# First k tables sent to all row blocks by TensorE through PSUM, and one region of SBUF for the tiles, 8 pairs larger, with every other tile taken backwards in its k phases

## The diff under test

The first k piece (layer 0, first tile) is built once, spread over the partitions as for DRAM, from eight loads shared by two DMA-issuing engines. TensorE multiplies it by a 0/1 matrix, four matmuls, which puts the table parts for steps 0 and 1 into PSUM on all partitions; VectorE spreads step 0 from there, and ScalarE copies step 1 into its table. The direct build of the first table by VectorE and GpSimd, and the table read of step 1, are gone. The order of the first loads differs. The two tile buffers become one region of 2 x 64 + 8 pairs; the tiles sit 8 pairs off, and every other tile is taken from its last chunk to its first in phase 0 of odd tiles and in phase 3 of even ones. Two chunks of the next tile are loaded before phase 3 begins, stores follow without a lag, and phase 0 asks for a store two chunks older. Small tables are laid into parts of the region that are free at the start.

```diff
-DEPTHS = {"dve": 4, "pool": 3}
-WARMUPS = 28
+DEPTHS = {"dve": 3, "pool": 3}
+WARMUPS = 20
 PARTS = 2
-LAG = 3
-AHEAD = 3
-LENT = 59
+EXTRA = 8
+AHEAD = 5
+LENT = 57
...
+    SENT_STEPS = 2
+    X_AT = (0, PAIRS + EXTRA)
+    Y_AT = (PAIRS, EXTRA)
+    AHEAD_CHUNKS = EXTRA // GROUP_PAIRS
+    def falling(tile, p):
+        return PHASES[p][0] == "k" and (tile + (p > 0)) % 2 == 1 and (tile, p) != (len(TILES) - 1, len(PHASES) - 1)
+    def chunk(tile, p, b):
+        return GROUPS - 1 - b if falling(tile, p) else b
+    def in_order(step, slots):
+        if falling(*STEPS[step][:2]):
+            return range(STEP_GROUPS - slots.stop, STEP_GROUPS - slots.start)
+        return slots
     def chunks_of(step):
         if step == 0:
-            return [("dve", range(0, 1)), ("act", range(1, 2)), ("dve", range(2, 3)), ("act", range(3, 4))]
+            return [("dve", range(slot, slot + 1)) for slot in range(STEP_GROUPS)]
         tile, p, _ = STEPS[step - 1]
         if p % 2 == 0:
-            return [("dve", range(0, 2)), ("dve", range(2, 4))]
+            return [("dve", in_order(step, slots)) for slots in (range(0, 2), range(2, 4))]
+        chunks = [("act", range(0, 2)), ("pool", range(2, 3)), ("dve", range(3, 4))]
         if tile < BLOCKS:
-            return [("act", range(0, 3)), ("dve", range(3, 4))]
-        return [("act", range(0, 2)), ("pool", range(2, 3)), ("dve", range(3, 4))]
+            chunks = [("act", range(0, 3)), ("dve", range(3, 4))]
+        return [(b, in_order(step, slots)) for b, slots in chunks]
...
-        tiles_sb = [sb(f"tile{h}", [P, PAIRS, SIDE, SB]) for h in range(2)]
+        region = sb("tile", [P, 2 * PAIRS + EXTRA, SIDE, SB])
...
+        to_all, first_factors, ident, warm = lend(PAIRS + LENT, E * P, PIECE * FACTORS, P, 1)
+        *late_factors, dve_diag, pieces = lend(2 * PAIRS, *[PIECE * FACTORS] * 2, PIECE * M, 2 * PIECE * M)
+        diags = {"dve": dve_diag.rearrange("p (r n) -> p r n", n=M), "pool": pool_diag}
...
+        third = prod[:, SLOTS - 1, :, :].rearrange("p j t -> p (j t)")
+        half_table, bank = PIECE * M, GROUP * P // 2
+        sent_to = [idle[:, :half_table], third[:, :half_table],
+                   third[:, bank:bank + half_table], third[:, bank + half_table:bank + 2 * half_table]]
...
-                eng.wait_ge(built["dve" if slots[-1] * GROUP < late.start else "pool"], 1)
+                eng.wait_ge(sent, slots[-1] * GROUP // PIECE + 1)
+            elif step < SENT_STEPS:
+                eng.wait_ge(sent_copied, step)
...
             kind, layer = PHASES[p]
-            buf = tiles_sb[(tile + 1 - layer) % 2]
+            first = (Y_AT, X_AT)[layer][tile % 2]
             if kind == "k":
-                return buf[:, b * GROUP_PAIRS:(b + 1) * GROUP_PAIRS, :, :]
-            return buf[:, :, b * GROUP:(b + 1) * GROUP, :]
+                first += chunk(tile, p, b) * GROUP_PAIRS
+                return region[:, first:first + GROUP_PAIRS, :, :]
...
-            load_factors(sp, "dve", 0)
-            load_first_x(0)
+            load_factors(sp, "dve", 0, range(E // 2))
+            for c in range(3):
+                load_first_x(c)
             load_factors(sp, "pool", 0)
-            load_first_x(1)
             sp.dma_start(base_sb[:, :, :], base.rearrange("l p n -> p l n")).then_inc(base_loaded, 16)
-            load_first_x(2)
+            save(0)
+            load_first_x(3)
+            load_first_x(4)
+            load_columns(2)
+            load_first_x(5)
+            load_columns(3)
             load_factors(sp, "pool", 1)
-            load_first_x(3)
-            save(0)
-            load_first_x(4)
-            load_columns(1)
-            load_first_x(5)
-            load_columns(2)
-            load_factors(sp, "pool", 2)
-            load_first_x(6)
-            load_columns(3)
-            load_first_x(7)
-            for c in range(8, GROUPS):
+            for c in range(6, GROUPS):
                 load_first_x(c)
-                if c % 2:
-                    load_factors(sp, "pool", (c + 1) // 2 - 2)
+                if c in (9, 12):
+                    load_factors(sp, "pool", c // 3 - 1)
+            for i in range(4, 7):
+                load_factors(sp, "pool", i)
+            load_factors(sp, "dve", 1)
             load_factors(sp, "dve", 2)
-            load_factors(sp, "dve", 3)
-            for i in range(7, 1 + 2 * LAYERS * ROUNDS):
+            for i in range(7, 2 * LAYERS * ROUNDS):
                 load_factors(sp, "pool", i)
             save(1)
             for i in range(K_SLOTS // 2, K_SLOTS):
                 load_columns(i)
-            load_factors(sp, "dve", 4)
+            load_factors(sp, "dve", 3)
...
+                if p == 2 and r == ROUNDS - 1 and tile + 1 < len(TILES):
+                    for b in range(AHEAD_CHUNKS):
+                        if tile:
+                            sp.wait_ge(stored[GROUPS - 1 - b], tile * 16)
+                        load_x(tile + 1, b)
                 if p == 3:
-                    for c in range(r * STEP_GROUPS, (r + 1) * STEP_GROUPS):
-                        if tile + 1 == len(TILES):
-                            store(tile, c)
-                            continue
-                        sp.wait_ge(multiplied, group(tile, p, c) + 1)
-                        load_x(tile + 1, c)
-                        if c >= LAG:
-                            store(tile, c - LAG)
-                    if r == ROUNDS - 1 and tile + 1 < len(TILES):
-                        for c in range(GROUPS - LAG, GROUPS):
-                            store(tile, c)
+                    for b in range(r * STEP_GROUPS, (r + 1) * STEP_GROUPS):
+                        if tile + 1 < len(TILES) and b + AHEAD_CHUNKS < GROUPS:
+                            sp.wait_ge(multiplied, group(tile, p, b) + 1)
+                            load_x(tile + 1, b + AHEAD_CHUNKS)
+                        store(tile, b)
...
+            dve.tensor_copy(to_all.rearrange("p (s e) -> p s e", e=E),
+                            ident[:, :].rearrange("p (s o) -> p s o", o=1).broadcast_to([P, P, E])
+                            ).then_inc(to_all_ready, 1)
             make(dve, "dve", 0)
-            spread(0, at=0)
-            make(dve, "dve", 1)
-            spread(0, at=2)
+            spread(0)
...
-                if p == 0 and tile:
-                    act.wait_ge(stored[b], tile * 16)
+                if p == 0 and tile and b >= AHEAD_CHUNKS:
+                    act.wait_ge(stored[b - AHEAD_CHUNKS], tile * 16)
                 if group(tile, p, b) == LENT // GROUP_PAIRS:
-                    act.wait_ge(built["dve"], 2)
+                    act.wait_ge(built["dve"], 1)
+                    act.wait_ge(sent, SENT_STEPS * 2)
...
-            load_factors(act, "dve", 1)
+            load_factors(act, "dve", 0, range(E // 2, E))
             act.wait_ge(masks_ready, 4)
             act.activation(warm[:, :], same_e[:, :1], ACT.Copy).then_inc(warmed, 1)
             act.wait_ge(warmed, 1)
-            spread(0)
+            act.wait_ge(sent, SENT_STEPS * 2)
+            act.activation(k_table[:, 1, :, :].rearrange("p r n -> p (r n)"), third[:, bank:bank + 2 * half_table], ACT.Copy
+                           ).then_inc(sent_copied, 1)
...
+            def send(step):
+                if step == 0:
+                    pe.wait_ge(to_all_ready, 1)
+                    pe.wait_ge(*built_by("dve", "piece", (0, 0)))
+                for half in range(2):
+                    share = step * 2 + half
+                    pe.matmul(sent_to[share], to_all[:, share * P:(share + 1) * P],
+                              pieces[:, 0, :, :].rearrange("p r n -> p (r n)"),
+                              start=True, stop=True).then_inc(sent, 1)
+            send(0)
...
+                    slot = in_order(step, range(s, s + 1))[0]
+                    if s in [in_order(step, slots)[0] for _, slots in chunks_of(step)]:
...
+                    if g == 1:
+                        send(1)
+                    if g == SLOTS - 1:
+                        pe.wait_ge(*filled_by(0, STEP_GROUPS - 1))
+                        pe.wait_ge(sent_copied, 1)
                     for j in range(GROUP):
-                        at = b * GROUP + j
+                        at = chunk(tile, p, b) * GROUP + j
```

More of the change, by code:

```diff
@@ L1 @@
+import itertools
 from contextlib import ExitStack
@@ L100, in build, with lend @@
         base_sb = sb("base_sb", [P, LAYERS, M])
-        warm = sb("warm", [P, 1])
-        late_factors = sb("dve_factors", [P, 2, PIECE, FACTORS])
         pool_factors = sb("pool_factors", [P, DEPTHS["pool"], PIECE, FACTORS])
-        diags = {b: sb(f"{b}_diag", [P, PIECE, M]) for b in items}
+        pool_diag = sb("pool_diag", [P, PIECE, M])
+        def lend(first, *sizes):
+            room = region[:, first:, :, :].rearrange("p a t w -> p (a t w)")
+            ends = list(itertools.accumulate(sizes))
```

(103 more changed lines are left out.)

24 lines of the change are left out of this document (9 added, 15 removed).

## The program it belongs to

```python
wI = w + jnp.eye(16)
ret = jnp.einsum('BGMTS,GMN->BGNTS', x, wI)
hq = jnp.einsum('BGMTS,BTGIM->BGITS', x, qw1)
ret = ret + jnp.einsum('BGITS,BTGIM->BGMTS', hq, qw2)
hk = jnp.einsum('BGMTS,BSGIM->BGITS', x, kw1)
ret = ret + jnp.einsum('BGITS,BSGIM->BGMTS', hk, kw2)
ret = ret + x * qdd[row] + x * kdd[column]
```

## The kernel as it stood

| what | value |
|---|---|
| time, median of 2 runs | 520.01 us (519.9 to 520.12) |
| the profiled execution's own time | 514.46 us |
| its span on the slowest core (core 4) | 512.7 us, cores 496.1 to 512.7 us |
| TensorE matrix instructions, 4096 | 475.3 us busy, idle before them 22.8 us |
| VectorE, ScalarE, GpSimd busy | 349.2, 301.1, 156.7 us |
| DMA, sum and rate over the span | 87.32 MB, 170 GB/s |
| DMA rate in the slices of the three tile turns | mostly 302 to 324 GB/s |
| one GpSimd table of 16 rows (means of its five instructions) | 649 + 1067 + 754 + 779 + 738 ns |
| sizes of one load | x chunk 512 KB, factors 280 KB, k table half 128 KB read |

### Profiler output for the unedited kernel

How to read it: one execution, slowest core, us unless ns; L and a number is a source line. 1 busy time by engine, 2 the same in 40 slices (tenths; PEclk the granted TensorE clock), 3 DMA queues, 4 the chain that set the end, 5 groups by cost and what they waited for, 6 DMA issues and landing times.

```text
span 512.7 us, 9952 instructions; the slowest of 8 cores (496.1 to 512.7 us)
## 1 busy us (share of the span) xinstructions
PE 483.2 (94%) x4152; PEld 479.4 (94%) x4152; DVE 349.2 (68%) x253; ACT 301.1 (59%) x394; POOL 156.7 (31%) x185
## 2 busy tenths in 40 slices
PE   7588899999999699999999979999999989999996
PEld 7588899999999599999999979999999979999995
DVE  3385378978795158973888528884679618896485
ACT  3424795559934399457965467355853549445840
POOL 2327699900000069999200012101130012100310
PEclk9879999999999989999999989999999989999998
DMA  7799722337999953433999990000699990000298
GB/s 170 201 253 263 158 68 69 92 85 167 302 310 313 289 155 102 116 108 75 263 310 305 318 255 2 1 1 1 174 312 315 324 271 2 2 1 1 89 300 268
DMA packets 88748, 87.32 MB, mean 170 GB/s; under 512 B 10624, under 2 KB 84608, under 8 KB 88704
## 3 DMA queue, kind: packets, MB, share of 16 engines
q1 hardware_dynamic: 87552, 86.40, 60.5%
q10 hardware_dynamic: 1152, 0.29, 0.3%
HBM read 52.59 MB, written 34.08 MB: 169 GB/s over the span
## 4 chain that ended last, share of the span: by engine, by line
PE 77%; DMA 14%; ACT 3%; SPq 2%; ACTq 1%; issue 1%; DVE 1%
PE prod L520 77%; DMA out_tiles<-tile 6%; DMA tile<-x_tiles 6%; ACT ring L475 2%; DMA tile<-k_factors 1%; ACTq L293 1%; DMA columns<-pieces 1%; SPq L305 1%; ACT tile L484 1%; SPq L334 0%; SPq L311 0%; DVE dve_diag L202 0%; DVE tile L429 0%; DVE tile L204 0%; SPq L281 0%
## 5 line engine op out<-in xcount | busy, mean ns | idle before, releaser
L520 PE MATMUL prod<-tile,ring 128*128 128x128 f32 x4096 | 475.3, 277 | 22.8 <-ACT tile L484 9.0
L520 PEld LDWEIGHTS prod<-tile,ring 128*128 128x128 f32 x4096 | 471.5, 191 | 26.5 <-ACT tile L484 10.1
L484 ACT ACTIVATE tile<-prod 128x1024 f32<-128x1024 f32 x128 | 131.0, 1024 | 164.7 <-PE prod L520 131.7
L433 DVE TENSOR_TENSOR tile<-prod,tile 128x1024 f32<-128x1024 f32 x125 | 152.9, 1223 | 103.9 <-PE prod L520 100.4
L422 DVE TENSOR_TENSOR ring<-k_table,mask 128x2048 f32<-128x2048 f32 (+1 forms) x49 | 92.5, 1911 | 24.2 <-PE prod L520 14.4
L422 DVE TENSOR_TENSOR ring<-q_table,mask 128x2048 f32<-128x2048 f32 (+1 forms) x48 | 91.4, 1925 | 17.9 <-PE prod L520 17.9
L475 ACT ACTIVATE ring<-q_table,same_e 128x384 f32<-128x384 f32 (+1 forms) x128 | 84.8, 863 | 10.3 <-PE prod L520 8.6
L475 ACT ACTIVATE ring<-k_table,same_e 128x384 f32<-128x384 f32 (+2 forms) x136 | 84.8, 821 | 9.9 <-PE prod L520 7.7
L202 POOL TENSOR_TENSOR pool_diag<-same_m,pool_factors 128x256 f32<-128x256 f32 x33 | 21.4, 649 | 116.7 <-DMA pool_factors<-q_factors 103.9
L414 POOL TENSOR_TENSOR ring<-q_table,same_e 128x1024 f32<-128x1024 f32 x8 | 15.7, 1958 | 122.5 <-PE prod L520 122.5
L414 POOL TENSOR_TENSOR ring<-k_table,same_e 128x1024 f32<-128x1024 f32 x7 | 13.7, 1959 | 94.0 <-PE prod L520 94.0
(11 more groups left out here) (21 smaller groups left out, 11.8 us busy)
## 6 DMA issues: line engine op xcount, KB each, us to landing
tile<-x_tiles SPq DMA_DIRECT2D x64, 512.0 KB, 9.4
out_tiles<-tile SPq DMA_DIRECT2D x61, 512.0 KB, 10.2
pool_factors<-q_factors SPq DMA_DIRECT2D x32, 280.0 KB, 2.9
k_table<-columns SPq DMA_DIRECT2D x62, 128.0 KB, 4.3
out_tiles<-tile SPq DMA_DIRECT2D x6, 256.0 KB, 3.8
dve_factors<-k_factors SPq DMA_DIRECT2D x24, 35.0 KB, 3.3
columns<-pieces SPq DMA_DIRECT2D x4, 128.0 KB, 2.3
tile<-k_factors ACTq DMA_DIRECT2D x8, 35.0 KB, 6.9
```

The source lines that it names most:

```text
L433: dve.tensor_tensor(there, products(tile, p, b), there, ALU.add).then_inc(dve_evac, 1)
L484: act.activation(tile_of(tile, p, b), products(tile, p, b), ACT.Copy).then_inc(act_evac, 1)
L520: last = pe.matmul(prod[:, g % SLOTS, j, :], ring[:, step % RINGS, s * GROUP + j, :, :].rearrange("p n e -> p (n e)"), cols, start=True, s ...
```

## On the chip

The kernel now needs 3.6% less time.

| | before | after |
|---|---|---|
| median of the runs, us | 516.95 (10 runs) | 495.58 (11 runs) |
| ratio after to before | | 0.9635, 95% interval 0.9588 to 0.9682 |
| the profiled execution's own time, us | 514.46 | 494.17 |
| its span, us | 512.7 | 492.3 |
| TensorE: busy in the 4096 matrix instructions, idle before them, us | 475.3, 22.8 | 468.1, 8.6 |

The change is faster by 3.65%: 18.9 us of the 516.95 us that the kernel before took in the runs beside it. The two medians alone would give a ratio of 0.9587 (21.4 us), at the lower end of the interval. The 520.01 us that was known ahead came from two runs of the kernel before; the others lie between 511.4 and 520.89 us. The ratios leave out disturbed runs: one of the 11 after, of 556.52 us, and among the experiments two of the four with the start alone, of 505.19 and 566.69 us.

A forecast was written before the change was run, and what follows sets the result against it. TensorE was taken to bound the kernel, with only its waits and low clock to win: 6 us at the start, 8 us of turn stops and 2 us of dearer instructions make 16 us, giving 504 us, range 498 to 514.

The forecast's parts named there:

- What bounds it: Whole kernel: TensorE, whose 4096 matrix instructions take 475.3 us of the 512.7 us span; their number stays unchanged.
- The start gains 6 us: Start, tile 0: about 1.4 MB fewer ahead of the last x, at 223 GB/s 6 us; last x near 48 us.
- A late first table is hidden: Start: the first matmul comes later, but x sets the pace, so the delay costs nothing.
- The first matmul at 14 us: Start: first matmul estimated at 14 us, where the kernel before had it at 9.45 us.
- 8 us of stops: Tile turns: of 9.0 us in four TensorE stops for evacuations, which wait for stores, 8 us were taken off.
- 2 us of dear instructions: First turn: instructions cost 115 ns against 113 ns steady, 2.4 us there; 2 us counted over three turns.
- The offset's two halves: Tile turns: two chunks loaded ahead and a store two chunks older give about 3.4 us each at 310 GB/s.
- The way to the other side: Start and phase 1: matmuls after 16 us at low clock, q tables hold, turns DMA-bound: 523 us; slower by over 2% 0.04.

## Review

### Why the prediction was right, and where it was off

The kernel became 3.65% faster because TensorE no longer waits for DMA at two places of about equal worth: at the start for input that stood behind other loads, and at the tile turns for stores that shared a full DMA with the next tile's loads. With the new start alone the kernel took 0.9767 of the time before, with the new turns alone 0.9772. The forecast was 16 us, measured were 18.9 us by the ratio. The predicted 504 us and its range of 498 to 514 us stood on a time before of 520 us, and 0.9635 of that is 501 us, inside the range. The measured median of 495.58 us lies below the range, 5.4 us under those 501. About 3 of the 5.4 us come from the kernel before, which took 516.95 us in the runs beside the change; the rest is the difference between the ratio of 0.9635 and that of the two medians, 0.9587.

- **What bounds it: right.** TensorE's instructions cost the same 112 to 113 ns before and after in the steady stretch. What went were its waits (22.8 us idle before matmuls became 8.6 us) and dear instructions (475.3 us busy became 468.1 us).
- **The start gains 6 us, since 1.4 MB fewer stand ahead of the last x, at 223 GB/s: the cause right in the main, the size partly luck.** The long run of matmuls behind phase 0 of the first tile began at 63.2 us before and at 56.8 us after, in the median of the cores; call it the mark. On one and the same chip the mark was at 61.2 us with the old start and at 55.3 us with the new. The last x landed at 46.2 us instead of 53.7, where the forecast had 48. Putting 1.57 MB of needless x loads back, and nothing else, moved the mark to 62.5 us and the time from 0.9635 to 0.9766, so bytes ahead of x do count. But the queue held one load of row factors fewer, not two, so only 1.1 MB were gone: 5 us at 223 GB/s, and an estimated 4.3 us at what the 1.57 MB cost. What gave the rest of the 7.5 us is open; five loads in flight instead of three, and an earlier first table, were not tried alone.
- **A late first table is hidden, since x sets the pace: right for the table.** With step 1's table fetched through DRAM again TensorE stopped 4.47 us for it on the slowest core, and the mark moved by only 1.3 us. Sending that table by TensorE is the eye-catching part of the change and is itself worth little. That x sets the pace to the end holds on only half of the cores: on the other four TensorE stopped for x last at 29.0 to 29.9 us and then ran through, on the slowest one at 126 ns an instruction up to the mark.
- **The first matmul at 14 us: too late.** It ran at 10.86 us. The factors of the piece, split between two issuing engines, were there at 6.5 us instead of 13.7 us, and the piece (the first k table) was ready at 8.5 us instead of 16. This did not enter the sum.
- **The turns, 8 us of stops and 2 us of dear instructions: the stops right, the instructions too small.** What follows the mark fell by 13.6 us on the slowest cores (443.5 to 429.9 us) and by 7.1 us in the median of all. On the slowest cores the stops there fell from 10.6 to 2.3 us, by 8.3 us, close to the 8. The matmuls themselves took 432.9 us and now 427.6 us: 5.3 us where 2 us, taken from one stretch behind the first turn, had been counted.
- **The offset's two halves, two chunks loaded ahead and a store two chunks older to wait for, count alike at 3.4 us: wrong.** With evacuations waiting for their own chunk's store again, the ratio was 0.9687, not told apart from the change's 0.9635. With no chunk loaded ahead it was 0.9854: TensorE then waited 9.0 us for x behind 100 us on the slowest core. Slack given to the stores alone only changed which transfer came late. (In that kernel the last load also stood behind 15 stores, not 13; that share was not measured apart.)
- **The way to the other side, a late table chain and postponed q tables that would give 523 us, did not come about.** GpSimd's postponed q tables held nothing up: the wait at the mark is 0.2 us, as before.

One more thing made the gain on the metric larger than on a typical core. In the profiled execution before, one die's cores took 509.0 us and the other's 498.3; after, 488.1 and 488.7 us. The three cores with the longest stops behind the mark (9.7 to 10.6 us) were the three slowest, and they gained most, 17.7 to 27.4 us.

### What to carry to other kernels

Where a double buffer turns over under full DMA, look for the transfer that has to wait for a free place while the DMA engines are idle, and lend it a few places; an offset region taken alternately forwards and backwards gives them at the price of 8 pairs, not of a third buffer. Move the loads and the stores of such a burst together, as slack for one kind alone turns into a wait for the other. At a start that is fed by DMA, count the bytes ahead of the last piece of input, load by load in the queue's own order, before looking at latencies: here a stop of 4.47 us for a table moved what followed by only 1.3 us.

### What the runs showed of the hardware

- Two chunks of head start were issued late at the first turn. On core 4 after, the issuing queue was busy with table reads until 107.9 us, when phase 3 had already begun, at 105.4 us. This is its timeline (start us, us):

```profile
102.33 5.56 SPq L375 DMA_DIRECT2D k_table<-columns  x8
107.94 1.69 SPq L345 DMA_DIRECT2D tile<-x_tiles  x3
```

  So there the first turn got three loads at once instead of one at each multiplied chunk. Whether that filled the DMA any sooner is not shown: from 110 to 120 us this core moved 350 GB/s and the same core with the new start alone 226, but the medians of the eight cores are 230 and 273 GB/s.
- In the burst of the first turn, from 120 to 160 us, each of the eight cores of the changed kernel moved 292 to 348 GB/s in every 10 us stretch, with all eight running. The Trainium skill, page "DMA: Bandwidth & Descriptors", section Bandwidth, puts a core's half of its HBM domain at about 358 GB/s when both cores stream; these stretches agree, all of them below it, and the highest at this turn with the new start alone was 360 GB/s, at the figure.
- TensorE's clock after short stops. With stops of 2.46 and 2.62 us at 21 and 26 us, core 6 after had a granted clock of 0.54 from 24 to 32 us and 0.82 from 32 to 40 us, so mostly the lower of its two levels, 1.2 GHz, in the first of them, and 1.00 again from 40 us:

```profile
24.00:32.00 8.00, 5.38 (x28) 5.11 (x28) 3.35 (x2) 1.02 (x1) 3.77 (x5) 0.54 1.01 285
32.00:40.00 8.00, 8.00 (x61) 8.00 (x61) 3.04 (x2) 3.82 (x4) 3.78 (x5) 0.82 1.01 298
40.00:48.00 8.00, 8.00 (x73) 8.00 (x72) 3.83 (x2) 4.37 (x5) 4.81 (x7) 1.00 0.93 283
```

  By then it no longer waits for x at all; from 32 to 40 us it does 61 instructions in 8 us where it later does 73. On that core the low clock has become a limit of the start beside the bytes. Core 4 of the same execution kept a granted clock of 1.00 in all these stretches.
